# Running attention, gate and up, and down into each other without common ends

**Profiler page.** One profiled execution on the slowest core, in us unless ns is written; L12 is line 12 of the kernel. 1 busy time (PEld: TensorE's weight loads), 2 busy tenths in 40 slices (PEclk: granted clock), 3 DMA queues, 4 the chain that ended last, 5 costly groups with the idle time before them and its releaser, 6 DMA issues.

```text
span 2219.3 us, 31277 instructions; the slowest of 8 cores (2194.0 to 2219.3 us)
## 1 busy us (share of the span) xinstructions
PE 1606.3 (72%) x9379; PEld 724.2 (33%) x9379; DVE 1695.4 (76%) x1554; ACT 1088.1 (49%) x1638; POOL 1175.2 (53%) x561
## 2 busy tenths in 40 slices
PE   1215766766666762787879887887759899958999
PEld 1113333433333332333332222222214344443444
DVE  6877999999999996599978878898826888860111
ACT  2536666665455442445438789999922333320000
POOL 5166888888888881244455545655513555540000
PEclk8657787787897885889995778889859999988999
DMA  5415110122100108678543333433349333226542
GB/s 154 141 50 95 29 30 20 29 64 61 34 25 20 39 10 204 128 162 184 137 114 94 97 89 110 114 97 103 107 95 192 80 78 78 58 57 158 146 131 93
DMA packets 251509, 205.67 MB, mean 93 GB/s; under 512 B 158289, under 2 KB 206994, under 8 KB 251218
## 3 DMA queue, kind: packets, MB, share of 16 engines
q1 hardware_dynamic: 229570, 193.81, 33.7%
q0 software_dynamic: 20912, 8.72, 3.6%
q10 hardware_dynamic: 864, 1.15, 0.2%
HBM read 112.68 MB, written 58.26 MB: 77 GB/s over the span
## 4 chain that ended last, share of the span: by engine, by line
PE 31%; DVE 22%; issue 11%; ACT 10%; DVEq 9%; DMA 5%; POOL 4%; SPq 4%; POOLq 2%; ACTq 1%
DVE h_s L697 12%; PE ps L1468 7%; PE ps L1380 6%; ACT prob L1260 4%; PE ps L1168 3%; DVEq L738 3%; PE ps L1189 3%; PE ps L1472 3%; POOL hc_s L711 3%; DVEq L766 3%; ACT dA_s L627 2%; DMA swp<-raw 2%; PE ps L1192 2%; DVEq L1048 2%; POOLq L208 2%
## 5 line engine op out<-in xcount | busy, mean ns | idle before, releaser
L711 POOL TENSOR_TENSOR hc_s<-h_s,C_b 128x1024 bf16<-128x1024 f32 x256 | 549.6, 2147 | 115.4 <-DVE h_s L697 89.4
L1260 ACT ACTIVATE prob<-ps,shf_s 128x512 bf16<-128x512 f32 (+3 forms) x640 | 351.7, 656 | 41.8 <-PE ps L1172 28.0
L627 ACT ACTIVATE dA_s<-delta_b,w_acol 128x1024 bf16<-128x1024 bf16 x256 | 291.3, 1141 | 136.1 <-DVE h_s L697 135.0
L786 POOL TENSOR_TENSOR q_w<-q_r,q_ns 128x1024 bf16<-128x1024 f32 (+1 forms) x132 | 247.6, 1876 | 184.6 <-DVE q_r L769 167.9
L535 PE MATMUL ps<-diag,uT_s 128*128 128x128 bf16 x2048 | 187.9, 246 | 209.6 <-DVE h_s L697 207.4
L750 POOL TENSOR_TENSOR q_v<-q_v,q_rs 128x1024 f32<-128x1024 f32 (+1 forms) x84 | 201.7, 2402 | 245.6 <-DVE q_rs L742 245.5
L697 DVE TENSOR_TENSOR_SCAN h_s<-dA_s,carry,ps 128x1024 f32<-128x1024 bf16 x128 | 289.7, 2325 | 8.2 <-PE ps L535 7.9
L697 DVE TENSOR_TENSOR_SCAN h_s<-dA_s,ps 128x1024 f32<-128x1024 bf16 x128 | 282.8, 2264 | 16.0 <-PE ps L535 14.6
L535 PEld LDWEIGHTS ps<-diag,uT_s 128*128 128x128 bf16 x2048 | 147.8, 111 | 336.2 <-issue 333.4
L769 DVE SCALAR_TENSOR_TENSOR q_r<-q_sq,q_v 128x1024 f32<-128x1024 f32 (+1 forms) x84 | 187.2, 2229 | 12.6 <-issue 1.0
L1380 PE MATMUL ps<-wg_b,xqT 128*128 128x512 bf16 (+1 forms) x768 | 170.7, 366 | 30.4 <-DMA xqT<-xq_scr 18.3
(11 more groups left out here) (139 smaller groups left out, 2419.7 us busy)
## 6 DMA issues: line engine op xcount, KB each, us to landing
q_v<-w_gate SPq DMA_DIRECT2D x22, 512.0 KB, 4.0
q_v<-w_up SPq DMA_DIRECT2D x22, 512.0 KB, 4.0
hq_scr<-q_w SPq DMA_DIRECT2D x40, 256.0 KB, 2.2
xa<-x SPq DMA_DIRECT2D x16, 512.0 KB, 9.9
C_b<-c_scr SPq DMA_DIRECT2D x32, 256.0 KB, 6.5
xp_s<-x SPq DMA_DIRECT2D x16, 512.0 KB, 4.8
x_scr<-xp_s SPq DMA_DIRECT2D x16, 512.0 KB, 3.2
xc<-x_scr SPq DMA_DIRECT2D x16, 512.0 KB, 10.6
```

The costliest lines, as they stand in the source:

```text
L627: act.activation(slot(t["dA_s"], s % 3, HF), slot(t["delta_b"], u % 2, HF), Act.Exp, scale=t["w_acol"][:, dc * 16 + n:dc * 16 + n + 1]).th ...
L711: pool.tensor_tensor(slot(P.t["hc_s"], s % 5, HF), slot(P.t["h_s"], s % 3, HF), slot(P.t["C_b"], n, HF), Alu.mult).then_inc(P.sem("sc_hc"), 1)
L786: pool.tensor_tensor(blocks(slot(P.t["q_w"], k % 3, 1024)[:, 0:w], w), blocks(slot(P.t["q_r"], k % 2, 1024)[:, 0:w], w), ns, Alu.mult).the ...
L1260: act.activation(slot(P.t["prob"], (2 * V + hh) % 8, 512)[:, lo:512], P.bank(2 * (V % 2) + hh)[:, lo:512], Act.Exp, bias=P.t["shf_s"][:, c ...
```

**Timings so far.**

| what | before |
|---|---|
| time, median of 3 runs | 2224.16 us (2223.71 to 2229.65) |
| the profiled execution's own time | 2220.8 us |
| span of its slowest core (core 3) | 2219.3 us |
| spans of the 8 cores | 2194.0 to 2219.3 us |
| TensorE busy (share of the span) | 1606.3 us (72%) |
| VectorE busy | 1695.4 us (76%) |
| ScalarE busy | 1088.1 us (49%) |
| GpSimd busy | 1175.2 us (53%) |

**Task.**

```
xn   = layernorm(x)
attn = softmax(causal(rotate(q) @ rotate(k).T / 8)) @ v @ w_o      # q, k, v = xn @ w_qkv

def fp4_linear(x, w):            # both sides quantized to FP4 in blocks of 16
    return fp4_quant_dequant(x) @ fp4_quant_dequant(w).T
h    = silu(fp4_linear(xn, w_gate)) * fp4_linear(xn, w_up)
out  = x + attn + fp4_linear(h, w_down)
```

**Modification.** The fences of the last three stages go: those between attention and gate and up, and between gate and up and down, on all five engines. Semaphores on single buffers take their place.

- `xqT` is loaded in 8 slabs (all 2048 tokens, 128 features each), each over a part of q whose scores are finished; slices 0 and 1 of the gate and up weights are loaded over finished k, beside the slabs. SyncE issues them between the steps of groups 25 to 31 of attention.
- The last 8 spreads of the softmax sums are issued behind the first gate and up product.
- `w_down` is loaded once the last attention group is normalized; the stores of h follow it on SyncE's queue, as before.
- `w_o` is loaded (in two halves, over freed weight slices) and the first tile of h is loaded before gate and up ends. In the first three token tiles of down, the products with `w_o` come first, and those with h behind them.

```
-    ("hq_t", 128, 3 * 2816, BF16, 44 * K), ("x2_t", 128, 3 * DM, F32, 61 * K), ("wo_b", 128, 8 * 1024, BF16, 177 * K),
+    ("hq_t0", 128, 2816, BF16, 191 * K), ("hq_t1", 128, 2816, BF16, 44 * K), ("hq_t2", 128, 2816, BF16, 50 * K),
+    ("x2_t", 128, 3 * DM, F32, 61 * K), ("wo_b0", 128, 4 * 1024, BF16, 76 * K), ("wo_b1", 128, 4 * 1024, BF16, 92 * K),
...
 def spread_bank(P, g):
-    return P.bank(7 if g < 24 else g % 4)
+    return P.bank(7 if g < 24 else 6 + g % 2)
...
 def att_tensor(P, pe):
...
-    for g in range(24, 32):
-        att_spread(P, pe, g)
...
+def slab_load(P, sp, dc):
+    sp.wait_ge(P.sem("at_score"), unit0(25 + dc))
+    if dc == 0:
+        for i in range(3):
+            sp.wait_ge(P.sem(f"q_out{i}"), 16 * outs(i, 46))
+    sp.dma_start_transpose(out=P.t["xqT"][:, dc * T:(dc + 1) * T],
+                           in_=P.d["xq_scr"][:, dc * 128:(dc + 1) * 128]).then_inc(P.sem(f"xq_in{dc}"), 16)
+    if dc % 2 == 1:
+        slice_load(P, sp, dc // 2 % 2, ("wg" if dc < 4 else "wu",))
...
 def att_sync(P, sp):
-    for p in range(KD, NQ + 3):
-        step_sync(P, sp, p)
+    for g in range(32):
+        for p in att_steps(g):
+            step_sync(P, sp, p)
+        if g >= 25:
+            slab_load(P, sp, g - 25)
+    slab_load(P, sp, 7)
     for i in range(3):
         sp.wait_ge(P.sem(f"q_out{i}"), 16 * outs(i, NQ))
+    sp.wait_ge(P.sem("at_norm"), 32)
+    for i in range(2):
+        sp.dma_start_transpose(out=slot(P.t["wd_b"], i, 11264).rearrange("p (f m) -> p f m", f=11),
+                               in_=P.d["wd_scr"][:, 1408 * i:1408 * i + 1408]).then_inc(P.sem("wd_in"), 16)
...
 def gu_sync(P, sp):
-    slice_load(P, sp, 0)
-    for g in range(4):
-        sp.dma_start_transpose(out=P.t["xqT"][:].rearrange("p (c t) -> p c t", c=8)[:, :, g * 512:(g + 1) * 512],
-                               in_=P.d["xq_scr"][g * 512:(g + 1) * 512, :]).then_inc(P.sem(f"xq_in{g}"), 16)
-    slice_load(P, sp, 1)
-    for i in range(2):
-        sp.dma_start_transpose(out=slot(P.t["wd_b"], i, 11264).rearrange("p (f m) -> p f m", f=11),
-                               in_=P.d["wd_scr"][:, 1408 * i:1408 * i + 1408]).then_inc(P.sem("wd_in"), 16)
     for k in range(NU):
         hq_store(P, sp, k)
         if k % 8 == 7 and k // 8 + 2 < 6:
             slice_load(P, sp, k // 8 + 2)
-    for i in range(3):
-        sp.wait_ge(P.sem(f"q_out{i}"), 16 * outs(i, QH + NU))
+        if k == 43:
+            h_load(P, sp, 0)
...
 def gu_tensor(P, pe):
...
             if i >= 3:
                 pe.wait_ge(P.sem("gu_mult"), i - 2)
+            elif i >= 1:
+                pe.wait_ge(P.sem("at_taken"), 30 + i)
...
             mm.then_inc(P.sem("gu_mm"), 1)
+            if i == 0:
+                for g in range(24, 32):
+                    att_spread(P, pe, g)
...
 def gu_gpsimd(P, pool):
     for k in range(NU + 1):
+        if k == 42:
+            wo_load(P, pool)
...
+def h_load(P, sp, tt):
+    for i in range(3):
+        sp.wait_ge(P.sem(f"q_out{i}"), 16 * outs(i, QH + 41 + tt // 2))
+    sp.dma_start_transpose(out=P.t[f"hq_t{tt % 3}"][:].rearrange("p (f m) -> p f m", f=22),
+                           in_=P.d["hq_scr"][tt * 128:(tt + 1) * 128, :]).then_inc(P.sem(f"hq_in{tt % 3}"), 16)
...
+def wo_load(P, pool):
+    pool.wait_ge(P.sem("gu_mm"), 80)
+    for i in range(2):
+        pool.dma_start(out=P.t[f"wo_b{i}"][:].rearrange("p (c m) -> p c m", c=4),
+                       in_=P.d["w_o"][i * 512:(i + 1) * 512, :].rearrange("(c p) m -> p c m", p=128)
+                       ).then_inc(P.sem("wo_in"), 16)
...
 def down_tensor(P, pe):
-    t = P.t
+    pe.wait_ge(P.sem("wo_in"), 32)
     pe.wait_ge(P.sem("wd_in"), 32)
+    for tt in range(3):
+        for hf in range(2):
+            pe.wait_ge(P.sem("gu_mult"), 94 + min(2, 2 * tt + hf))
+            down_wo(P, pe, tt, hf, True)
     for tt in range(NT):
         pe.wait_ge(P.sem(f"hq_in{tt % 3}"), 16 * (tt // 3 + 1))
+        if tt == 3:
+            pe.wait_ge(P.sem("q_rounded"), QH + NU)
         for hf in range(2):
...
+            mm = down_h(P, pe, tt, hf, tt >= 3)
+            if tt >= 3:
+                mm = down_wo(P, pe, tt, hf, False)
             mm.then_inc(P.sem("dn_mm"), 1)
```

More of the change, by code:

```diff
@@ L1207, in att_spread @@
     if g >= 1:
-        pe.wait_ge(P.sem("at_norm"), g if g <= 24 else max(24, g - 3))
+        pe.wait_ge(P.sem("at_norm"), g if g <= 24 else g - 1)
     for hh in range(2):
@@ L1329, in hw, with slice_load @@
     return 2 * NSLICES[k // 8][1]
-def slice_load(P, sp, s):
+def slice_load(P, sp, s, which=("wg", "wu")):
     o, w = NSLICES[s]
@@ L1335, in slice_load @@
         sp.wait_ge(P.sem("gu_mm"), 16 * (s - 1))
-    for tile, scr in (("wg_b", "wg_scr"), ("wu_b", "wu_scr")):
-        sp.dma_start_transpose(out=slot(P.t[tile], s % 2, 4096).rearrange("p (kc m) -> p kc m", kc=8)[:, :, 0:w],
-                               in_=P.d[scr][o:o + w, :]).then_inc(P.sem(f"gu_in{s % 2}"), 16)
+    for nm in which:
+        sp.dma_start_transpose(out=slot(P.t[nm + "_b"], s % 2, 4096).rearrange("p (kc m) -> p kc m", kc=8)[:, :, 0:w],
+                               in_=P.d[nm + "_scr"][o:o + w, :]).then_inc(P.sem(f"gu_in{s % 2}"), 16)
 def hq_store(P, sp, k):
@@ L1371, in gu_tensor @@
         pe.wait_ge(P.sem(f"gu_in{s % 2}"), 32 * (s // 2 + 1))
-        if s == 0:
-            pe.wait_ge(P.sem(f"xq_in{k // 2}"), 16)
         for jj in range(2):
@@ L1377, in gu_tensor @@
                 pe.wait_ge(P.sem("gu_mult"), i - 2)
+            elif i >= 1:
+                pe.wait_ge(P.sem("at_taken"), 30 + i)
             for b, tile in ((i % 3, "wg_b"), (3 + i % 3, "wu_b")):
                 for kc in range(8):
+                    if i == 0 and b == 0:
+                        pe.wait_ge(P.sem(f"xq_in{kc}"), 16)
                     mm = pe.matmul(P.bank(b)[:, 0:w], t["xqT"][:, kc * T + tt * 128:kc * T + (tt + 1) * 128],
@@ L1397, in gu_scalar @@
                                Act.Silu).then_inc(P.sem("gu_silu"), 1)
+        if k == 1:
+            act.wait_ge(P.sem("at_norm"), 32)
         if k >= 1:
@@ L1426, in gu_gpsimd @@
             q_scale_back(P, pool, QH + k - 1, hw(k - 1))
+def h_load(P, sp, tt):
[3 more added lines that the diff above has]
+                           in_=P.d["hq_scr"][tt * 128:(tt + 1) * 128, :]).then_inc(P.sem(f"hq_in{tt % 3}"), 16)
 def down_sync(P, sp):
+    sp.wait_ge(P.sem("gu_mm"), 2 * NU)
     for tt in range(NT):
@@ L1433, in down_sync @@
             sp.wait_ge(P.sem(f"out_done{tt % 3}"), 16 * (tt // 3))
-        sp.dma_start_transpose(out=slot(P.t["hq_t"], tt % 3, 2816).rearrange("p (f m) -> p f m", f=22),
-                               in_=P.d["hq_scr"][tt * 128:(tt + 1) * 128, :]).then_inc(P.sem(f"hq_in{tt % 3}"), 16)
+        if tt >= 1:
+            h_load(P, sp, tt)
         sp.dma_start(out=slot(P.t["x2_t"], tt % 3, DM),
@@ L1449, in out_store @@
                  in_=slot(P.t["x2_t"], tt % 3, DM)).then_inc(P.sem(f"out_done{tt % 3}"), 16)
-def down_gpsimd(P, pool):
-    pool.dma_start(out=P.t["wo_b"][:].rearrange("p (c m) -> p c m", c=8),
-                   in_=P.d["w_o"].rearrange("(c p) m -> p c m", p=128)).then_inc(P.sem("wo_in"), 16)
-    pool.wait_ge(P.sem("wo_in"), 16)
+def wo_load(P, pool):
[4 more added lines that the diff above has]
+                       ).then_inc(P.sem("wo_in"), 16)
@@ new lines, in down_gpsimd, with down_wo, down_h @@
+def down_gpsimd(P, pool):
+    pool.wait_ge(P.sem("wo_in"), 32)
+def down_wo(P, pe, tt, hf, first):
+    t = P.t
+    for dc in range(8):
+        mm = pe.matmul(P.bank(2 * (tt % 4) + hf), t["avT"][:, dc * T + tt * 128:dc * T + (tt + 1) * 128],
+                       t[f"wo_b{dc // 4}"][:, dc % 4 * 1024 + hf * 512:dc % 4 * 1024 + (hf + 1) * 512],
+                       start=(first and dc == 0), stop=(not first and dc == 7))
+    return mm
+def down_h(P, pe, tt, hf, first):
+    t = P.t
+    for fc in range(22):
+        mm = pe.matmul(P.bank(2 * (tt % 4) + hf), t[f"hq_t{tt % 3}"][:, fc * 128:(fc + 1) * 128],
+                       t["wd_b"][:, fc * 1024 + hf * 512:fc * 1024 + (hf + 1) * 512],
+                       start=(first and fc == 0), stop=(not first and fc == 21))
+    return mm
@@ L1458, in down_tensor @@
 def down_tensor(P, pe):
-    t = P.t
+    pe.wait_ge(P.sem("wo_in"), 32)
     pe.wait_ge(P.sem("wd_in"), 32)
+    for tt in range(3):
+        for hf in range(2):
+            pe.wait_ge(P.sem("gu_mult"), 94 + min(2, 2 * tt + hf))
+            down_wo(P, pe, tt, hf, True)
     for tt in range(NT):
         pe.wait_ge(P.sem(f"hq_in{tt % 3}"), 16 * (tt // 3 + 1))
+        if tt == 3:
+            pe.wait_ge(P.sem("q_rounded"), QH + NU)
         for hf in range(2):
-            b = 2 * (tt % 4) + hf
@@ L1497, in sync_program @@
     att_sync(P, sp)
-    P.fence(sp, "sync")
     gu_sync(P, sp)
-    P.fence(sp, "sync")
     down_sync(P, sp)
@@ L1513, in tensor_program @@
     att_tensor(P, pe)
-    P.fence(pe, "tensor")
     gu_tensor(P, pe)
```

(7 more changed lines are left out.)

**After the run.** Faster: a run takes 2.4% less time than it did.

| | before | after |
|---|---|---|
| time, median | 2226.9 us (2223.71 to 2309.53) | 2169.45 us (2168.08 to 2178.97) |
| ratio after to before, 95% interval | | 0.9756 (0.9717 to 0.9795) |
| span of the slowest core in the profile | 2219.3 us (core 3) | 2168.8 us (core 2) |
| TensorE busy (share of the span) | 1606.3 us (72%) | 1587.2 us (73%) |

A forecast was written before the change was run, and what follows sets the result against it. TensorE was taken to set the end around the two hand-overs. From 2224 us, 28 us came off at each hand-over and 8 us were added for longer attention: 2176 us, range 2152 to 2206 us.

The forecast's parts named there:

- Whatever TensorE gains at a hand-over comes off the end: Between the hand-overs and behind the second TensorE runs without a gap, so gains shorten the kernel unless a stage gets longer.
- First hand-over: From attention to gate and up: loading during attention and shorter later waits gain 18 + 4 + 6 = 28 us.
- 18 us of loads gone: Between the last spreads (1639.1 us) and first gate product (1657.4), loads of transposed x and first slices move into attention.
- 4 us of the reciprocal hidden: At the start of gate and up, the first gate and up product ahead of the spreads hides about 4 us.
- 6 us of later waits gone: In gate and up, w_down loads start earlier relative to the products, halving TensorE's 12.0 us wait for VectorE.
- Second hand-over: From gate and up to down: w_o and h's first tile loaded before, w_o's products in front; gain 28 us.
- 32 us, of which 4 remain: From the last up product's start (1977.8) to w_o's landing (2009.9); about 4 us remain for VectorE to free banks.
- Attention gets 8 us longer by the slabs: In attention's last quarter, about 8 MB of slabs and slices share the weight pieces' queue; late pieces hold up ScalarE, 8 us.
- The way to the other side: Slabs transpose slowly, each holding pieces back 8 us or more; attention 65 us longer, kernel 2233 us; slower given 0.04.

**Why the prediction was right.**

The forecast was 2176 us, in a range of 2152 to 2206 us, and faster with a chance of 0.92; measured were 2169.45 us, 2.4% less than before. **The main cause is that TensorE stands still far less at the two ends of stages. The first gain (23.0 us) is nearly all that of the fence behind attention, in which SyncE had stood 20.2 us before it could load anything. The second (28.0 us) is that of w_o and the first tile of h being there, with w_o's products in front, 17.1 us, and of the fence before down, 10.9 us.** The gains are read from stages, as medians over the cores: gate and up, from the last reciprocal of the softmax sums to the last up product, took 354.2 us before and 331.2 us after, and the rest of the kernel 240.6 and 212.6 us. With the first hand-over changed alone the kernel took 0.9919 of the time before, with the second alone 0.9873; together these are 46 us of the 54 us, within the intervals, so the gains add.

- *Whatever TensorE gains at a hand-over comes off the end.* Held. Behind both, TensorE runs at a granted clock of 1.00, 39.79 of 40 us busy (40.00 before); attention stayed at 460 us.
- *First hand-over: 18 us of loads gone, 4 us of the reciprocal hidden, 6 us of later waits gone, 28 us.* Measured 23.0 us. The 18 us held. The later waits of TensorE for VectorE fell from 12.0 to 3.7 us, 8 us instead of 6. The term that was wrong is the 4 us for putting the first gate and up product ahead of the spreads (the products that spread the reciprocals of the softmax sums over the 64 rows of a head). TensorE's wait for the reciprocal, 3.8 us, is gone, but another stands in its place: the last slab of x can only be loaded when the last scores are done, so the first product stood 4.2 us for the last two slabs, and took 9.8 us (1623.7 to 1633.5) until the spreads followed. Put behind the spreads again, gate and up took 328.4 us against 331.2 us, so nothing was gained by it. What 18 and 8 leave over the 23 us, 3 us, is a difference and was not measured by itself.

TensorE's waits at this hand-over before the change (line waited for: us in total, times, longest), 1600 to 1800 us:

```profile
PE ps L1380 <- DMA xqT<-xq_scr: 18.3, 1, 18.3
PE ps L1380 <- DVE hh_s L1413: 8.2, 1, 8.2
PE ps L1211 <- DVE rcp_s L1292: 3.8, 1, 3.8
```

- *Why the 18 us go.* The forecast gave this to loading during attention. That is not the cause. With all loads held until the last score was done, and the fence gone, gate and up took 331.8 us, against 330.4 us with the loads during attention and 352.6 us before, on the same four cores. The fence let the loads begin only after the reciprocal, the spreads and the last division; without it they run beside these. The loads over finished q and k add 1.4 us by this comparison, or 3.4 us against the kernel that has the same order of spreads (328.4 us); the spread between executions is of that size. The size was right, and its reason only in half.
- *Second hand-over: 32 us, of which 4 remain, 28 us.* Measured 28.0 us, but that the size fits is in part luck. The forecast counted the 32 us as standing still. In them 22 products with h ran, 6.2 us; TensorE stood 21.2 us for the first tile of h, which was issued only behind the fence at 1988.65 us, and then 4.5 us for w_o, 25.8 us in all. After the change it stands 2.4 us (the last up product started at 1955.1 and w_o's first product at 1957.7), so 23.4 us of waits are gone. Some 4 us more came from a term that the forecast did not have: before, the first products behind the gap ran slower (granted clock 0.81 from 1999 to 2010 us and 0.72 from 2010 to 2020 us), 6.21 and 6.00 us where 4.91 us is the rule, and 3.57 us where 1.89 us is; after the change the clock stays at 1.00 there. With the fence alone put back the rest of the kernel took 10.9 us more; with h's products ahead of w_o's, 4.1 us more.

TensorE before the change, 1970 to 2030 us (start us, duration us, engine, line, operation; in brackets the idle time before it):

```profile
1999.26 6.21 PE L1468 MATMUL ps<-wd_b,hq_t 128*128 128x512 bf16 x22 [21.23 <-DMA hq_t<-hq_scr]
2010.01 3.57 PE L1472 MATMUL ps<-wo_b,avT 128*128 128x512 bf16 x8 [4.54 <-DMA wo_b<-w_o]
2013.38 6.00 PE L1468 MATMUL ps<-wd_b,hq_t 128*128 128x512 bf16 x22
2019.22 1.89 PE L1472 MATMUL ps<-wo_b,avT 128*128 128x512 bf16 x8
2020.95 4.91 PE L1468 MATMUL ps<-wd_b,hq_t 128*128 128x512 bf16 x22
```

- *Attention gets 8 us longer by the slabs.* It did not: 459.8 us before and 460.4 us after. On cores 4 to 7 it took 459.7 us without the slabs and 461.8 us with them, so some 2 us are not ruled out. The DMA share rose from 0.37 to 0.61 (1500 to 1550 us) and from 0.39 to 0.76 (1550 to 1580 us), but the weight pieces for w_down of 512 KB landed in 4.2 us (median) instead of 4.1, and ScalarE of the slowest core stayed 49.57 of 50 us busy. This cost, 7 us too high, and the first gain, 5 us too high, nearly cancel, which is luck: 28 + 28 - 8 = 48 us were forecast, and the stages give 23.0 + 28.0 - 0.6 = 50.4 us. The time moved by 54 us, with 46 to 63 us as its interval.
- *The way to the other side, slabs so slow that attention gets 65 us longer.* A slab took SyncE 2.6 to 5.1 us to issue and landed in 5.9 to 7.8 us; the pieces between them were not held up.

The Trainium skill, "DMA: Bandwidth & Descriptors", section "Issuing engines are not separate DMA queues", says that transfers started by ScalarE, SyncE or GpSimd run on the same 16 DMA engines and interleave. The traces are in line with it: with only the first hand-over changed, w_o was issued by GpSimd beside h's first tile, issued by SyncE, and the tile took 18.3 us; the tiles of h after the change, nearly all of them loaded without w_o beside them, landed in 5.3 us (median).

**What to carry to other kernels.**

The fence between two stages charged the next stage's loads with the tail of the slowest engine; look for the row in which the issuing queue itself waits in the fence, here 20.2 us, before moving loads into the stage ahead. Taking the fence away and waiting on single buffers brought nearly all of the first gain, and the loads placed inside attention at most a few microseconds of it. When a gap is priced, the work that runs inside it is taken off (here 6.2 of 32 us), and the products that ran slower behind it are added (some 4 us). What is loaded once and needed at the start of a stage (w_o) is loaded in the stage before as soon as its place is free, and work that needs nothing from the stage before goes first, to fill the wait for what does.

**What the runs showed of the hardware.**

Six slabs and three slices, 6 MB of transposing loads, were issued between 1485 and 1593 us, beside attention, and cost it little: 460.4 us with them, 459.8 us before. From 1550 to 1580 us the DMA share was 0.76 at 187 GB/s with them (core 2), and 0.37 at 101 GB/s without them (core 5 of the kernel without early loads), and ScalarE was busy 29.57 and 29.58 of 30 us. Core 5 after the change had its ScalarE busy for 27.51 us of that stretch, and its attention took 461.4 us against 459.9 us before.

The spreads, products of fp32 with 8 rows, keep TensorE busy without a gap, and yet the granted clock stays at its lower level all through them. The windows of the kernel before (columns as above):

```profile
1626.00:1639.00 13.00, 13.00 (x32) 3.98 (x28) 4.82 (x7) 0.00 (x0) 0.00 (x0) 0.52 0.00 1
```

and of the kernel after:

```profile
1628.00:1630.00 2.00, 0.53 (x3) 0.24 (x3) 0.00 (x0) 0.00 (x0) 0.00 (x0) 0.50 1.17 264
...
1634.00:1648.00 14.00, 14.00 (x34) 3.40 (x31) 5.33 (x8) 1.48 (x2) 0.00 (x0) 0.50 0.00 1
```

During the spreads the clock is at its lower level, 1.2 GHz, in both, though TensorE is busy 14.00 of 14 us. It had fallen around a wait: after the change it is 1.00 from 1626 to 1628 us and 0.50 from 1628 us on, while TensorE stands for the slabs; before, it is 1.00 from 1620 to 1626 us, with the 3.8 us wait for the reciprocal, and 0.50 from 1628 us on. The eight up products just ahead of the spreads took 3.62 us where eight of the same size take 1.89 us later, at 1.00. So the hand-over costs more than its gaps: products placed there ran at about half speed.
